# A graph layer that picks its winning edges by ranking lists: VectorE does all own chunks and lists first and folds 16 of 52 narrow tiles

## The chip, the cores and the metric

One Trainium2 chip. The program runs on 8 cores, each with its own eighth of the target rows, and no core talks to another. The metric is the device time of the slowest core in microseconds, median of 3 runs. The profile is of one execution, on core 4, the slowest of it.

## The reference

```python
h = jnp.maximum(_layernorm(x, axis=-1), 0.0)             # x: 8192 x 128
proj = jnp.einsum('nf,hfo->hno', h, W)                    # 4 heads
scores = leaky_relu(s_src[:, :, None] + s_tgt[:, None, :], negative_slope=0.2)
attn = jax.nn.softmax(adj[None, :, :] + scores, axis=1)   # over the sources i of a target j
vals = jnp.einsum('hij,hjo->hio', attn, proj) + h[None]
x = x + elu(vals).mean(axis=0)
```

adj is 8192 x 8192 in float32, with a full diagonal and otherwise one entry in a thousand, of up to 1e9. Against entries of this size the scores are nothing, so that the softmax of a column j is one for the source i with the largest entry and zero for the rest. What has to be computed is which columns have their largest entry in which row of the core's own 1024, and then the sum of the h of these columns for each own row. The kernel does this with tests that are cheap, on the upper halves (bfloat16) of the entries, and settles what is near with float32 reads. A general path for other inputs stands behind a flag and isn't run here.

## The kernel before, in words

In a core's view the matrix is turned: a row of it is a column j, 8192 of them; its 8192 entries are cut in own (1024), first (2048), second (2048) and third (3072). A column stays in the race as long as its best own entry isn't beaten. Each stage asks this of those that are left:

- **own**: all 8192 rows of own_upper, 16 chunks of 1 MB (four tiles of 128 rows each). SyncE loads them in a ring of six; chunk n + 6 is issued when VectorE has read chunk n. VectorE folds each by half three times (own_halves, L738 to L742). Four chunks are a group g; mark_own (L788 to L804) finds each row's best own entry and marks those above a bound from the diagonal.
- **A list** is made of what is marked: scan on VectorE (L778), ranks by two small matmuls of TensorE (L568, L569), place on VectorE (L859 to L870; the large one, L867, builds one-hot rows), packing by TensorE (L573), decode on VectorE (L885 to L904). In decode L897 or L895 puts out the indices, which release GpSimd's gathers, and L904 the bounds, which release ScalarE's comparisons. One bank of PSUM and one set of buffers serve all lists, in the order LISTS_IN_ORDER.
- **first**: list own g gives 8 tiles of 128 rows. GpSimd gathers them from first_upper by an indirect DMA each (L478, 128 x 2048 bfloat16, 0.5 MB) in a ring of 21 slots; a gather waits until the tile 21 ahead of it has been used (semaphores narrow_sums and narrow_tops). ScalarE compares a tile with a sigmoid that sums over the row (compare_narrow, L660), or VectorE does it by folding the tile to its maximum (narrow_max, L922 to L928). mark_first (L813 to L820) judges the 8 tiles of a g and the second list is made from them.
- **second**: 5 tiles of each g, again narrow, gathered from second_upper. judge_second (L829 to L832) judges a g; two g together make a third list (keys_of, scan_keyed, place, decode).
- **third**: 8 tiles of each of two lists (deep, 128 x 3072) with a block of float32 and the row of x for each (blocks_x). compare_deep (L668) on ScalarE, deep_max (L934 to L942) on VectorE; locate (L1006), block_max, located and judge_deep on VectorE.
- then the tied row, the sums by one-hot matmuls on TensorE, the projection, the elu and the output.

In all there are 52 narrow tiles, numbered in the order NARROW, in which GpSimd gathers them and ScalarE takes them; NARROW_BY_VECTOR names those that VectorE folds. GpSimd's queue is written out by hand: the gathers by stage and group, and between them roots(k) (L516), the power -0.5 of a set of variances, which waits for VectorE (variances, L947 to L959). roots(1) stands ahead of the gathers of deep tiles 12 to 15. ScalarE's queue is written out too, with normalize(k) (L674), which waits for scales(k) of VectorE. VectorE's order is the list of calls at the end of its block. There mark_first(0) and mark_first(1) stand between the chunks of own groups 2 and 3, and wait there for ScalarE to have compared the tiles.

## Time and profile before

| what | us |
|---|---|
| median of 3 runs | 277.47 (276.25 to 278.41) |
| the profiled execution, slowest core | 276.75 |
| its span, first to last instruction, core 4 | 274.9 |
| spans of the eight cores | 266.7 to 274.9 |
| VectorE busy | 173.1 |
| ScalarE busy | 183.3 |
| GpSimd busy | 116.5 |
| TensorE busy | 44.2 |
| moved by DMA | 54.91 MB, mean 200 GB/s |

A duration is read from the profiled execution. Start times are from the start of its span. The profiled time has 1.85 us more than the span, which lie around it.

### The profile page before, as it was taken

Reading aid. Unit: us, or ns where it says so; the run is one execution under the profiler, and the core shown is the slowest. Engines: PE = TensorE matmul, PEld = TensorE weight load, DVE = VectorE, ACT = ScalarE, POOL = GpSimd, SP = SyncE. Lnnn points to the kernel's source line nnn. Section 1 sums busy time; section 2 is a strip of 40 time slices with the busy share of each in tenths; the row PEclk is TensorE's granted clock in tenths of the full one; section 3 lists DMA queues with packets and bytes.
Section 4 is the critical chain, followed back from the end, with each engine's and each line's share of the span. In section 5 each row is a group of like instructions: output and inputs, shape, how many; then the busy total and the mean of one; then the engine's idle time right before and its main releaser. Section 6 shows DMA issues by size and latency. Waiting matters only on the chain.

```text
span 274.9 us, 1541 instructions; the slowest of 8 cores (266.7 to 274.9 us)
## 1 busy us (share of the span) xinstructions
PE 44.2 (16%) x229; PEld 25.2 (9%) x229; DVE 173.1 (63%) x573; ACT 183.3 (67%) x184; POOL 116.5 (42%) x165
## 2 busy tenths in 40 slices
PE   0500010100000010010000000001620810029780
PEld 0100000000000000010000000001200600025330
DVE  0637999920009999983569810634999728968493
ACT  5998000544489999699999499999487661044450
POOL 8400038255000515787502777770665710250072
PEclk9999999999999999999999999999975575557997
DMA  7999999999992373999930699993582850040002
GB/s 194 290 239 285 309 324 316 347 325 322 328 321 83 113 222 111 258 315 299 288 146 0 146 275 304 299 320 135 139 221 69 219 192 0 0 131 16 2 24 63
DMA packets 16165, 54.91 MB, mean 200 GB/s; under 512 B 3415, under 2 KB 6021, under 8 KB 14040
## 3 DMA queue, kind: packets, MB, share of 16 engines
q0 software_dynamic: 11040, 36.61, 44.7%
q1 hardware_dynamic: 3392, 17.30, 19.7%
q10 hardware_dynamic: 1716, 0.82, 1.3%
q14 instruction: 13, 0.11, 0.2%
q8 instruction: 4, 0.07, 0.1%
HBM read 63.93 MB, written 0.52 MB: 234 GB/s over the span
## 4 chain that ended last, share of the span: by engine, by line
DVE 34%; issue 25%; ACT 14%; DMA 13%; POOL 9%; PE 2%; another core or an unknown queue 1%; SPq 0%; DVEq 0%; POOLq 0%
ACT arena L660 13%; POOL arena L478 8%; DMA arena<-own_upper 7%; DVE arena L867 3%; DVE arena L738 3%; DMA arena<-first_upper,arena 3%; DMA arena<-blocks_x,arena 2%; DVE arena L740 2%; DVE arena L1075 2%; DVE arena L1193 1%; DVE arena L947 1%; DMA arena<-own_x,arena 1%; DVE arena L742 1%; DVE arena L934 1%; POOL arena L516 1%
## 5 line engine op out<-in xcount | busy, mean ns | idle before, releaser
L660 ACT ACTIVATE arena<-arena 128x2048 bf16<-128x2048 bf16 x49 | 102.0, 2082 | 15.8 <-DMA arena<-first_upper,arena 15.3
L478 POOL DMA_INDIRECT arena<-first_upper,arena x32 | 35.2, 1099 | 47.6 <-DVE arena L897 39.0
L668 ACT ACTIVATE arena<-arena 128x3072 bf16<-128x3072 bf16 x12 | 35.2, 2938 | 10.6 <-DMA arena<-third_upper,arena 10.6
L478 POOL DMA_INDIRECT arena<-second_upper,arena x20 | 22.3, 1116 | 30.2 <-DVE arena L897 24.5
L738 DVE TENSOR_TENSOR arena<-arena 128x2048 bf16<-128x2048 bf16 x16 | 19.7, 1229 | 14.9 <-DMA arena<-own_upper 14.9
L674 ACT ACTIVATE arena<-arena 128x128 f32<-128x128 f32 x25 | 10.0, 480 | 19.0 <-DVE arena L963 15.1
L516 POOL TENSOR_TENSOR arena<-arena 128x8 f32<-128x8 f32 (+1 forms) x4 | 5.7, 1434 | 39.5 <-DVE arena L959 39.5
L478 POOL DMA_INDIRECT arena<-blocks_x,arena x17 | 18.8, 1106 | 8.1 <-issue 8.1
L478 POOL DMA_INDIRECT arena<-third_upper,arena x16 | 16.8, 1048 | 12.8 <-DVE arena L895 8.4
L813 DVE TENSOR_TENSOR arena<-arena 128x8 f32<-128x8 f32 x4 | 0.7, 168 | 31.1 <-ACT arena L660 31.1
L867 DVE TENSOR_TENSOR arena<-arena 128x2048 bf16<-128x2048 uint32 (+2 forms) x11 | 19.3, 1751 | 0.0
L687 ACT ACTIVATE arena<-arena 128x1024 f32<-128x1024 f32 x19 | 18.2, 1043 | 0.0
L568 PE MATMUL bank<-arena 128*128 128x17 bf16 (+1 forms) x9 | 1.7, 194 | 101.3 <-DVE arena L778 94.6
L660 ACT ACT_TABLE_LOAD x1 | 1.3, 1283 | 24.3 <-DMA arena<-first_upper,arena 24.3
L581 PE MATMUL bank<-arena 128*128 128x256 f32 x32 | 12.9, 589 | 21.8 <-ACT arena L674 21.8
L573 PE MATMUL bank<-arena 128*128 128x40 bf16 (+2 forms) x132 | 6.1, 194 | 52.3 <-DVE arena L870 52.3
L581 PEld LDWEIGHTS bank<-arena 128*128 128x128 f32 x32 | 9.8, 315 | 25.0 <-DVE arena L1055 14.0
L740 DVE TENSOR_TENSOR arena<-arena 128x1024 bf16<-128x1024 bf16 x16 | 11.2, 698 | 0.5
L922 DVE TENSOR_TENSOR arena<-arena 128x1024 bf16<-128x1024 bf16 x3 | 2.1, 693 | 14.9 <-DMA arena<-second_upper,arena 13.7
L568 PEld LDWEIGHTS bank<-arena 128*128 128x128 bf16 x9 | 0.9, 105 | 104.0 <-DVE arena L778 97.2
L600 PE MATMUL bank<-arena 128*128 128x512 f32 x16 | 9.7, 754 | 3.4 <-DVE arena L1146 3.4
L552 POOL TENSOR_TENSOR arena<-arena 128x256 f32<-128x256 f32 x6 | 4.4, 728 | 12.9 <-DVE arena L1193 12.9
(204 smaller groups left out, 216.8 us busy)
## 6 DMA issues: line engine op xcount, KB each, us to landing
arena<-own_upper SPq DMA_DIRECT2D x16, 1024.0 KB, 22.2
arena<-x ACTq DMA_DIRECT2D x1, 512.0 KB
arena<-first_upper,arena POOLq DMA_INDIRECT x32, 10.3
out<-arena SPq DMA_DIRECT2D x4, 128.0 KB, 2.2
arena<-second_upper,arena POOLq DMA_INDIRECT x20, 7.1
arena<-blocks_x,arena POOLq DMA_INDIRECT x17, 6.0
arena<-W ACTq DMA_DIRECT2D x1, 256.0 KB, 24.0
arena<-third_upper,arena POOLq DMA_INDIRECT x16, 6.5
```

Of the source, the lines that this page charges most:

```text
L478: pool.indirect_dma_start(to, None, rows, bass.IndirectOffsetOnAxis(index, 0), bounds_check=last, oob_is_err=False).then_inc(landed, 16)
L516: pool.tensor_tensor(rstd[k], var[k], power[k], ALU.pow).then_inc(n_std, 1)
L573: mm = pe.matmul(slots_ps[:, 0:slots * c], at_lo[:, t, :], carried_of(tiles, slots, c)[:, t].rearrange("p k c -> p (k c)"), start=(t == 0) ...
L581: pe.matmul(agg_ps[at // 512][:, at % 512:at % 512 + SPAN], h_of[n], hot[n], start=(n < TT and at % 512 == 0 and n % WITHIN == 0), stop=(n ...
L600: pe.matmul(v_ps[t][:, :], ident, h_part[:, t, :].unsqueeze(1).to_broadcast([P, H, F]), start=True, stop=True)
L660: act.activation(ring_n[k % RN], ring_n[k % RN], ACT.Sigmoid, bias=start[:, n:n + 1], scale=scale[:, n:n + 1].bitcast(F32), accum_out=reac ...
L668: act.activation(third[n], third[n], ACT.Sigmoid, bias=from_d[:, n:n + 1], scale=scale_d[:, n:n + 1].bitcast(F32), accum_out=reach_d[:, n: ...
L674: ins = act.activation(h, rows, ACT.Relu, bias=nmr[k][:, i:i + 1], scale=rstd[k][:, i:i + 1])
L687: act.activation(ring_n[b].bitcast(F32), zero.to_broadcast([P, WIDE // 2]), ACT.Copy).then_inc(c_ring, 1)
L738: dve.tensor_tensor(half_1, rows[:, :, 0:w], rows[:, :, w:2 * w], ALU.max).then_inc(a_top, 1)
L740: step(dve.tensor_tensor(half_2, half_1[:, :, 0:w // 2], half_1[:, :, w // 2:w], ALU.max))
L867: step(dve.tensor_tensor(at_lo[:, 0:tiles, :], lo_i[:, 0:tiles].unsqueeze(2).to_broadcast([P, tiles, P]), iota_lo.unsqueeze(1).to_broadcas ...
```

## The change

- LISTS_IN_ORDER: all own lists, then all first, then the two second, then the tied one.
- VectorE: after own group 1 the chunks, marks and lists of groups 2 and 3 follow with no judged list among them. Then for each g the tiles of the next group are folded and its list is made.
- NARROW and GpSimd: first 0, 1, 2, second 0, first 3, second 1, 2, 3. roots(0) goes behind the gathers of deep tiles 0 and 1.
- ScalarE: all narrow tiles, then deep tiles 0 and 1, then normalize(0).
- VectorE folds 16 narrow tiles and not 3: two or three in each turn but the first.
- decode("second") comes directly behind its place; judge_own stands ahead of the folds of second 2 and 3.

```diff
@@ -149,7 +149,7 @@
     CLEARED_BY_POOL = (0, 1)
 
 
-    NARROW = (("first", 0), ("first", 1), ("second", 0), ("first", 2), ("second", 1), ("first", 3), ("second", 2),
+    NARROW = (("first", 0), ("first", 1), ("first", 2), ("second", 0), ("first", 3), ("second", 1), ("second", 2),
               ("second", 3))
     SIZE = {"first": FT, "second": ST}
     STARTS, at = {}, 0
@@ -158,8 +158,9 @@
         at += SIZE[turn[0]]
     NN = at
     assert NN == NG * (FT + ST)
-    NARROW_BY_VECTOR = {STARTS["first", 3] + 2,
-                        STARTS["second", 3] + 1, STARTS["second", 3] + 3}
+    VECTOR_OF = {("first", 0): (), ("first", 1): (4, 7), ("first", 2): (1, 4, 6), ("first", 3): (1, 4, 6),
+                 ("second", 0): (1, 3), ("second", 1): (1, 3), ("second", 2): (1, 3), ("second", 3): (1, 3)}
+    NARROW_BY_VECTOR = {STARTS[turn] + i for turn, own in VECTOR_OF.items() for i in own}
     DEEP_BY_VECTOR = {3, 7, 11, 14}
     DEEP_AHEAD = 2
     SUMMED_BY_VECTOR = {5, 7}
@@ -353,8 +354,8 @@
             ident=ident, x_own=x_own, h_own=h_own, x=x, out_t=out_t, rows=(rest0, rest1, own_x[:, 0:OWN])))
 
 
-        LISTS_IN_ORDER = [("own", 0), ("own", 1), ("first", 0), ("own", 2), ("first", 1), ("own", 3), ("first", 2),
-                          ("second", 0), ("first", 3), ("second", 1), ("tied", 0)]
+        LISTS_IN_ORDER = [("own", g) for g in range(NG)] + [("first", g) for g in range(NG)]
+        LISTS_IN_ORDER += [("second", l) for l in range(NP)] + [("tied", 0)]
         TILES = {"own": GT, "first": FT, "second": PAIR * ST, "tied": ND}
         SLOTS = {"own": FT, "first": ST, "second": TT, "tied": 1}
         CARRIED = {"own": C, "first": C, "second": C, "tied": 2}
@@ -522,14 +523,14 @@
                 pool.wait_ge(c_ring, RN - len(CLEARED_BY_POOL) + 1)
                 gather_first(0)
                 gather_first(1)
+                gather_first(2)
                 gather_second(0)
-                gather_first(2)
+                gather_first(3)
                 gather_second(1)
-                gather_first(3)
+                gather_second(2)
+                gather_second(3)
+                gather_deep(range(0, DEEP_AHEAD))
                 roots(0)
-                gather_second(2)
-                gather_deep(range(0, DEEP_AHEAD))
-                gather_second(3)
                 gather_deep(range(DEEP_AHEAD, TT))
                 gather_deep(range(TT, ND))
                 roots(2)
@@ -689,12 +690,10 @@
                         act.wait_ge(l_diag, 16)
                         act.activation(bound, diag_sb, ACT.Copy, scale=BELOW_STEP, bias=-GAP * BELOW_STEP).then_inc(c_own, 1)
                 act.activation(blocks, zero.unsqueeze(2).to_broadcast([P, ND, P + F]), ACT.Copy).then_inc(c_ring, 1)
-                for what, g in NARROW[0:6]:
+                for what, g in NARROW:
                     compare_narrow(what, g)
+                compare_deep(range(0, DEEP_AHEAD))
                 normalize(0, [h_own[:, t, :] for t in range(OT)], [x_own[:, t, :] for t in range(OT)])
-                compare_narrow(*NARROW[6])
-                compare_deep(range(0, DEEP_AHEAD))
-                compare_narrow(*NARROW[7])
                 compare_deep(range(DEEP_AHEAD, TT + 3))
                 normalize(1, h_of[0:TT], h_of[0:TT])
                 compare_deep(range(TT + 3, ND))
@@ -1098,49 +1097,51 @@
                     place("own", g - 1)
                     own_halves(g, 1)
                     decode("own", g - 1)
-                    if g >= 2:
-                        mark_first(g - 2)
                     own_halves(g, 2)
-                    if g >= 2:
-                        place("first", g - 2)
                     own_halves(g, 3)
-                    if g >= 2:
-                        decode("first", g - 2)
                     mark_own(g)
                 place("own", NG - 1)
                 decode("own", NG - 1)
-                mark_first(2)
-                place("first", 2)
-                decode("first", 2)
+
+                def fold(*turns):
+                    for what, g in turns:
+                        for i in VECTOR_OF[what, g]:
+                            narrow_max(STARTS[what, g] + i)
+
+                def next_list(g):
+                    mark_first(g)
+                    place("first", g)
+                    decode("first", g)
+
+                next_list(0)
+                fold(("first", 1))
+                next_list(1)
+                fold(("first", 2))
+                next_list(2)
+                fold(("second", 0), ("first", 3))
+                next_list(3)
                 keys_of(0)
                 judge_second(0)
+                fold(("second", 1))
                 judge_second(1)
                 scan_keyed(0)
                 flag_second(0)
                 place("second", 0)
+                decode("second", 0)
                 weights()
                 dve.wait_ge(l_x, 16)
                 variances(0, [x_own[:, t, :] for t in range(OT)], OT)
-                decode("second", 0)
-                for k in range(STARTS["first", 3], STARTS["first", 3] + FT):
-                    if k in NARROW_BY_VECTOR:
-                        narrow_max(k)
-                mark_first(3)
-                place("first", 3)
                 judge_own()
+                fold(("second", 2), ("second", 3))
                 scales(0)
-                decode("first", 3)
-                for k in range(STARTS["second", 2], NN):
-                    if k in NARROW_BY_VECTOR:
-                        narrow_max(k)
                 keys_of(1)
                 judge_second(2)
                 judge_second(3)
                 scan_keyed(1)
                 flag_second(1)
                 place("second", 1)
+                decode("second", 1)
                 spread()
-                decode("second", 1)
                 dve.wait_ge(n_h, 1)
                 step(dve.tensor_scalar(h_part, h_own, PART, PART, ALU.mult, ALU.add))
                 dve.tensor_scalar(w_part, w_sb, PART, None, ALU.mult).then_inc(e_part, 1)
```

VectorE, before: behind the decode of own list 1 (L904 is its last instruction) stands the judgement of first 0 (L813 to L820, a whole mark_first), and only then the next own chunk (L738).

```order
84 L904 TENSOR_SCALAR arena<-arena 128x8
85 L813 TENSOR_TENSOR arena<-arena 128x8
86 L814 SCALAR_TENSOR_TENSOR arena<-arena 128x8
87 L815 SCALAR_TENSOR_TENSOR arena<-arena 128x8
88 L778 SCALAR_TENSOR_TENSOR arena<-arena 128x8
89 L817 TENSOR_TENSOR arena<-arena 128x8
90 L818 TENSOR_TENSOR arena<-arena 128x8
91 L820 SCALAR_TENSOR_TENSOR arena<-arena 128x8
92 L738 TENSOR_TENSOR arena<-arena 128x2048
```

VectorE, now, at the same place (its lines have a number one lower, so L903 is that L904, L737 that L738, L787 the first of mark_own):

```order
84 L903 TENSOR_SCALAR arena<-arena 128x8
85 L737 TENSOR_TENSOR arena<-arena 128x2048
86 L739 TENSOR_TENSOR arena<-arena 128x1024
87 L741 TENSOR_TENSOR arena<-arena 128x512
88 L737 TENSOR_TENSOR arena<-arena 128x2048
89 L739 TENSOR_TENSOR arena<-arena 128x1024
90 L741 TENSOR_TENSOR arena<-arena 128x512
91 L787 TENSOR_TENSOR arena<-arena 128x1024
```

The judgement has gone from here; the next two chunks and the mark of own group 2 follow the decode directly.

VectorE, now, behind the decode of first list 0 (L903): two narrow tiles of first 1 are folded (L921 to L927 is one), then first 1 is judged (L812).

```order
179 L903 TENSOR_SCALAR arena<-arena 128x5
180 L921 TENSOR_TENSOR arena<-arena 128x1024
181 L923 TENSOR_TENSOR arena<-arena 128x512
182 L925 TENSOR_REDUCE arena<-arena 128x1
183 L927 TENSOR_SCALAR arena<-arena 128x1
184 L921 TENSOR_TENSOR arena<-arena 128x1024
185 L923 TENSOR_TENSOR arena<-arena 128x512
186 L925 TENSOR_REDUCE arena<-arena 128x1
187 L927 TENSOR_SCALAR arena<-arena 128x1
188 L812 TENSOR_TENSOR arena<-arena 128x8
```

Before, no fold stood ahead of the first two judgements of second.

GpSimd, before, from the first narrow gather on (L478 is a gather, L516 is roots):

```order
60 L478 DMA arena<-first_upper,arena 128x2048 x16
61 L478 DMA arena<-second_upper,arena 128x2048 x5
62 L478 DMA arena<-first_upper,arena 128x2048 x8
63 L478 DMA arena<-second_upper,arena 128x2048 x5
64 L478 DMA arena<-first_upper,arena 128x2048 x8
65 L516 TENSOR_TENSOR arena<-arena 128x8
66 L478 DMA arena<-second_upper,arena 128x2048 x5
67 L478 DMA arena<-third_upper,arena 128x3072
68 L478 DMA arena<-blocks_x,arena 128x256
```

GpSimd, now (L479 is a gather, L517 is roots):

```order
86 L479 DMA arena<-first_upper,arena 128x2048 x24
87 L479 DMA arena<-second_upper,arena 128x2048 x5
88 L479 DMA arena<-first_upper,arena 128x2048 x8
89 L479 DMA arena<-second_upper,arena 128x2048 x15
90 L479 DMA arena<-third_upper,arena 128x3072
91 L479 DMA arena<-blocks_x,arena 128x256
92 L479 DMA arena<-third_upper,arena 128x3072
93 L479 DMA arena<-blocks_x,arena 128x256
94 L517 TENSOR_TENSOR arena<-arena 128x8
```

first 2 has moved ahead of second 0, all of second ahead of the deep tiles, and roots(0) behind the first two of these.

## Rows read from the trace of the kernel before

**Rows 1.** Windows of core 4: length, busy (count) by engine, PEclk, DMA share, GB/s

```profile
57.00:82.00 25.00, 0.00 (x0) 0.00 (x0) 0.00 (x0) 13.65 (x13) 7.44 (x8) 1.00 0.98 324
82.00:168.00 86.00, 5.09 (x88) 3.70 (x88) 62.10 (x226) 79.24 (x83) 44.18 (x40) 1.00 0.65 192
168.00:208.00 40.00, 7.13 (x22) 3.26 (x22) 24.30 (x100) 34.38 (x27) 21.91 (x22) 0.94 0.75 228
```

**Rows 2.** Timeline of VectorE, its waits: start, duration, instruction, [idle before it]

```profile
82.48 0.17 DVE L813 TENSOR_TENSOR arena<-arena 128x8 f32<-128x8 f32 x1 [25.55 <-ACT arena L660]
...
129.21 0.17 DVE L813 TENSOR_TENSOR arena<-arena 128x8 f32<-128x8 f32 x1 [4.54 <-ACT arena L660]
...
139.53 0.17 DVE L829 SCALAR_TENSOR_TENSOR arena<-arena 128x5 bf16<-128x5 f32 x1 [4.17 <-ACT arena L660]
...
173.14 0.69 DVE L922 TENSOR_TENSOR arena<-arena 128x1024 bf16<-128x1024 bf16 x1 [13.75 <-DMA arena<-second_upper,arena]
```

**Rows 3.** DMA issues from 50 to 68: the last own chunk, median us to landing

```profile
arena<-own_upper SPq DMA_DIRECT2D x1, 1024.0 KB, 21.2
```

**Rows 4.** Costliest groups of the page: busy, mean ns, idle before and its main releaser

```profile
L660 ACT ACTIVATE arena<-arena 128x2048 bf16<-128x2048 bf16 x49 | 102.0, 2082 | 15.8 <-DMA arena<-first_upper,arena 15.3
L478 POOL DMA_INDIRECT arena<-first_upper,arena x32 | 35.2, 1099 | 47.6 <-DVE arena L897 39.0
```

**Rows 5.** Timeline of VectorE from 43 to 57: starts of own mark, chunks, placement, decode

```profile
43.16 0.69 DVE L788 TENSOR_TENSOR arena<-arena 128x1024 bf16<-128x1024 bf16 x1
...
46.98 1.27 DVE L738 TENSOR_TENSOR arena<-arena 128x2048 bf16<-128x2048 bf16 x1
...
49.39 0.16 DVE L859 SCALAR_TENSOR_TENSOR arena<-arena,bank 128x16 uint32<-128x16 f32 x1
...
53.17 1.22 DVE L738 TENSOR_TENSOR arena<-arena 128x2048 bf16<-128x2048 bf16 x1
...
55.49 0.19 DVE L885 CAST arena<-bank 128x40 bf16<-128x40 f32 x1
...
56.77 0.17 DVE L904 TENSOR_SCALAR arena<-arena 128x8 f32<-128x8 f32 x1
```

**Rows 6.** Timeline of VectorE: starts of keys_of, weights, decode of second 0, a fold

```profile
134.44 0.17 DVE L749 TENSOR_SCALAR arena<-arena 128x10 uint32<-128x10 bf16 x1
...
143.97 1.28 DVE L975 TENSOR_TENSOR arena<-arena,bank 128x512 f32<-128x512 f32 x2
...
149.10 0.19 DVE L885 CAST arena<-bank 128x40 bf16<-128x40 f32 x1
...
150.87 0.69 DVE L922 TENSOR_TENSOR arena<-arena 128x1024 bf16<-128x1024 bf16 x1
```

**Rows 7.** Timeline of VectorE: a fold, what follows it, and a stall

```profile
176.46 0.69 DVE L922 TENSOR_TENSOR arena<-arena 128x1024 bf16<-128x1024 bf16 x1 [1.13 <-issue]
...
178.56 0.16 DVE L749 TENSOR_SCALAR arena<-arena 128x10 uint32<-128x10 bf16 x1
...
188.51 0.24 DVE L865 TENSOR_TENSOR arena<-arena 128x80 f32<-128x80 uint32 x1 [1.85 <-remote]
```

**Rows 8.** The chain that ended last, in order of time: locates and roots(1)

```profile
194.97 2.25 DVE arena L1006 x16
...
208.20 1.67 POOL arena L516
```

**Rows 9.** Timeline of GpSimd: two gathers beside VectorE's work, and a late one

```profile
40.78 2.02 POOL L478 DMA_INDIRECT arena<-first_upper,arena  x1 [0.30 <-issue]
...
43.11 0.99 POOL L478 DMA_INDIRECT arena<-first_upper,arena  x1 [0.30 <-issue]
...
184.18 1.01 POOL L478 DMA_INDIRECT arena<-blocks_x,arena  x1 [0.31 <-issue]
```

**Rows 10.** DMA issues of the page: gathers, median us from issue to landing

```profile
arena<-first_upper,arena POOLq DMA_INDIRECT x32, 10.3
...
arena<-blocks_x,arena POOLq DMA_INDIRECT x17, 6.0
```

## The prediction

> **What bounds the kernel now.** I began with the busy time by stretch. From 57 to 82 VectorE does nothing (0.00, x0) while the transfers run at 324 GB/s; from 82 to 168 the share of the transfers falls to 0.65 and the rate to 192 GB/s, and no engine but ScalarE is near full (79.24 of 86) [rows 1]. So from 57 on neither the transfers nor VectorE is the limit; an order is. VectorE's waits come next: 25.55 us before the first judgement of a first list, 4.54 and 4.17 at two later ones, 13.75 for a narrow tile at 173.14 [rows 2]. The first is the costly one: it stands in VectorE's queue ahead of six own chunks, and the last of these, issued at 54.4, lands 21.2 us later [rows 3], at about 76. All of them lie in SBUF while VectorE waits. Last come the costliest groups: ScalarE's 49 narrow comparisons at 2.08 us, and GpSimd, which stood idle 47.6 us before the gathers of first, 39.0 of it for VectorE's lists [rows 4]. The chain is: lists of VectorE, gathers of GpSimd, comparisons of ScalarE, and again lists.
>
> **The change: own chunks and lists first.** VectorE is at 56.77 + 0.2 = 57.0 in both kernels when the new order begins [rows 5]. Left of the own part are six chunks (2.32 from 53.17 to 55.49 and 2.41 from 46.98 to 49.39: 2.35 each, 14.1), two marks (43.16 to 46.98, 3.8: 7.6), two placements (49.39 to 53.17, 3.8: 7.6), two decodes (55.49 to 57.0, 1.5: 3.0), and some 0.9 in which VectorE waits for TensorE to pack the last list, an estimate (a decode with nothing ahead of it) [rows 5]. 57.0 + 33.2 = 90.2. The chunks are there in time: the last is read at about 78. The third own list leaves at 57.0 + 3 x 2.35 + 2.35 + 3.8 + 3.8 + 0.7 = 74.7, and GpSimd now has it right behind the sixteen gathers it has issued, so that the transfers don't pause at 82.
>
> **Judged lists.** One costs 129.21 to 134.44, 5.2 [rows 2, 6]; four make 20.8. This is a loss at the first of them: it begins at 90.2 and not at 82.48, and the gathers of second(0) begin at about 94.4. What covers this is first(2), already gathered: eight tiles for ScalarE.
>
> **Folds.** A tile costs VectorE 176.46 to 178.56, 2.10 [rows 7], and ScalarE 2.08 [rows 4]. Thirteen tiles move: 27 us come off ScalarE and 27 go onto VectorE, which had 48 of waits in rows 2. Ten folds stand ahead of the first key step (21.0), two ahead of judge_second(1) (4.2), four ahead of the second key step (8.4).
>
> **The sum along VectorE.** 90.2 + 20.8 + 21.0 = 132.0. Keys and the judgement of second(0) are seven small instructions, 0.9 (estimate: 0.08 to 0.2 from start to start): 132.9. Two folds: 137.1. Judgement, scan and placement (139.53 to 143.97, 4.4): 141.5; packing not covered, 0.7 (estimate): 142.2; decode (149.10 to 150.87, 1.8): 144.0, with the third list out at 143.3. Weights and variances (143.97 to 149.10, 5.1): 149.1 [rows 2, 6]. judge_own 0.7, four folds 8.4, then keys to decode once more, 7.8: 166.0. Spread and the quarters, 1.4: 167.4. From the first locate to roots(1), which starts as soon as VectorE has the variances of the eight listed rows, it is 194.97 to 208.20, 13.2 [rows 8]: 180.6. One stall like the 1.85 at 188.51, where VectorE waited for nothing of the kernel [rows 7], I take once: 182.5.
>
> **The sum along GpSimd.** A gather costs 1.01 + 0.31 = 1.32 [rows 9]. From 143.3 four gathers: 148.6. roots(0) now stands behind them, waits for the variances at 149.1 and takes 1.67 with 0.1 ahead of it and 0.2 behind, 2.0 [rows 8]: 151.1. Twelve more gathers: 166.9; the last, a block, starts at 165.6 and lands 6.0 later [rows 10], 171.6. locate of that one (0.3) and the rest of the 13.2 without its 2.25 of locates: 182.8. That is later than 182.5, so it decides: roots(1) starts at 182.8 and not at 208.20, 25.4 earlier. Behind them stand the same eight gathers, the same judgements, the tied row and the projection; I keep them at their length. If TensorE meets the end with another granted clock, this is worth 2 us either way, an estimate.
>
> Profiled time 276.75 - 25.4 = 251.4; the median of before is 0.7 above its profiled time: **252.1 us**.
>
> **Does ScalarE keep up?** It ends first(0) by 82.4 in both [rows 2]. Then come 6, 5, 3, 5, 3, 3 and 3 tiles at 2.08. The tightest place is the last tile of first(3): GpSimd issues five of second(0) from 94.4 and eight of first(3) behind them, the last at about 110; 10.3 later [rows 10] it is 120, and ScalarE has it at 122.5. VectorE asks at 132.0 - 5.2 = 126.8: 4 us of slack. Slots: second(2) needs a tile folded at 118, and is issued at about 118. normalize(0) waits on ScalarE until 158.2 with deep tiles 2 to 6 behind it (four at about 3 us, done by 174); their judgement is at 184. Hidden; if that cover goes, each us counts fully.
>
> **The transfers.** From 82 to 208 the kernel moves 192 x 86 + 228 x 40 = 25.6 MB [rows 1]. The new one has to move this less four deep tiles with blocks (some 2.8 MB), so 22.8 MB, from 82 to 171.6: 254 GB/s. At 324 it takes 70 of these 90 us.
>
> **A rule weighed.** The gathers from 43 to 50 keep 0.99 while VectorE folds chunks without a pause, but that of 40.78 took 2.02 [rows 5, 9]. The Trainium skill says (SBUF — State Buffer, Who interferes with whom) that a VectorE instruction with two SBUF inputs contends with a GpSimd one that reads SBUF, and that one of them is fully blocked until the other ends. By the row at 43 the folds cost gathers nothing and the sum stays 252; by this rule a gather can wait for every fold it meets, and the sum would be that of rival 4.
>
> **Rivals.**
> 1. The transfers bound it. For: 228 GB/s is the mean from 168 to 208 [rows 1]. Against: that has pauses, and 57 to 82 has 324. At 228, 22.8 MB take 100 us: blocks at 182, roots(1) at 193, 15 us gained: 262.
> 2. Waits return to VectorE. For: 4 us of slack at first(3), and landings of 10.3 are a median. Each us late counts. Taking the two middle waits of before, 4.54 + 4.17 = 8.7 [rows 2]: 261.
> 3. The gain is hidden: what matters is when second(0) is listed, and this is 3 us later. ScalarE would then starve behind first(2) as long as before. Against: the DMA engines and VectorE have room. 277.
> 4. Slower: GpSimd's gathers are held up by VectorE, which now never pauses. With pitch p, GpSimd alone puts roots(1) at 94.4 + 43p + 2.0 + 6.0 + 0.3 + 10.9 = 113.6 + 43p (28 narrow gathers and 16 deep). At 1.32 that is 170, covered. At 2.02 + 0.3 = 2.32 [rows 9] it is 213.4, 5.2 late, and the eight gathers behind add 8.0: 291. It turns slower at p = 2.06.
>
> Bounds of what no row shows: a fold next to running gathers costs between 2.1 and 2.1 + 1.0 (what 40.78 lost), so 0 to 13 us; I take 0, the nearer row. A stall costs 0 to 4.
>
> **How the numbers follow.** Forecast 0.70 (own range 248 to 257), rival 1 0.11, rival 2 0.10, rival 3 0.05, rival 4 0.04. A difference within 1% can't be told from none here. Faster by over 1%: 0.70 + 0.11 + 0.10 = 0.91; same 0.05 (rival 3); slower 0.04. The range 247 to 262 takes in rivals 1 and 2.
>
> **What would show it.** Right: no wait of VectorE at about 57; own part ends near 90; VectorE nearly full from 57 to 167; third lists at 143 and 165 (before 150 and 193); gathers at 1.3; the transfers' share above 0.85 from 82 to 168; last eight gathers from about 185. Wrong: waits of 4 us and more before the judgements (rival 2), landings far over 10 us with a share near 1 (rival 1), GpSimd at pitch 2 (rival 4).

## The result, and the profile after

The changed kernel takes 269.97 us (median of 4 runs, 267.77 to 271.20), the kernel before 277.94 beside it on the same chip (276.25 to 283.16): a ratio of 0.973, with a 95% interval of 0.968 to 0.978. In some executions of any kernel here the cores of one die take longer at a lower granted clock; ratios leave such executions out, medians keep them. The forecast was 252.1 and the range 247 to 262. The profiled execution took 267.77 us. The first view is the span of each core.

```profile
core: us from the first to the last instruction, mean granted TensorE clock
core 0: 251.1 us, clock 0.904
core 1: 266.0 us, clock 0.916
core 2: 257.2 us, clock 0.919
core 3: 263.2 us, clock 0.910
core 4: 253.9 us, clock 0.901
core 5: 253.9 us, clock 0.909
core 6: 254.3 us, clock 0.897
core 7: 251.4 us, clock 0.910
```

Core 0 spans 251.1 us and core 1 266.0, with the same instructions and a higher clock. Before, all eight lay within 266.7 to 274.9. So two questions stand: did the schedule come out on core 0, and what happens on cores 1 and 3?

Core 0, busy time by stretch (columns as in [rows 1], which they answer to):

```profile
57.00:82.00 25.00, 0.94 (x18) 0.73 (x18) 23.90 (x49) 16.68 (x17) 14.43 (x13) 1.00 1.01 326
82.00:105.00 23.00, 2.15 (x38) 1.58 (x38) 19.59 (x79) 21.64 (x22) 13.10 (x12) 1.00 0.85 251
105.00:125.00 20.00, 0.61 (x10) 0.42 (x10) 18.30 (x52) 14.87 (x13) 15.68 (x15) 1.00 0.99 317
125.00:168.00 43.00, 2.55 (x36) 1.91 (x36) 38.40 (x150) 33.88 (x35) 24.28 (x22) 1.00 0.67 226
```

VectorE (the third pair) is busy 23.90 of 25 us behind 57 and 38.40 of 43 behind 125: it is full, as forecast. From 82 to 168 the transfers of core 0 run at 254 GB/s, which the forecast had for 82 to 171.6, at a share of 0.79, where it had named more than 0.85 as a sign of being right. The two rows of GpSimd on core 0 that end the two chains of the forecast, from the timeline (start, duration, and the idle time before it with its releaser), are the roots, with the last block of the first list between them:

```profile
150.34 1.69 POOL L517 TENSOR_TENSOR arena<-arena 128x8 f32<-128x8 f32 x1 [0.84 <-DVE arena L958]
...
165.43 1.01 POOL L479 DMA_INDIRECT arena<-blocks_x,arena  x1 [0.30 <-issue]
...
183.60 1.68 POOL L517 TENSOR_TENSOR arena<-arena 128x8 f32<-128x8 f32 x1 [3.22 <-DVE arena L958]
```

The forecast had this block's gather at 165.6 and roots(1) at 182.8.

The same windows on core 1:

```profile
82.00:105.00 23.00, 2.16 (x38) 1.58 (x38) 19.61 (x78) 23.00 (x23) 10.70 (x11) 1.00 0.92 288
105.00:125.00 20.00, 0.60 (x10) 0.42 (x10) 9.96 (x33) 18.47 (x19) 10.41 (x11) 1.00 0.98 317
125.00:168.00 43.00, 1.38 (x22) 0.95 (x22) 39.14 (x131) 24.24 (x22) 21.96 (x21) 1.00 0.55 180
168.00:200.00 32.00, 7.54 (x22) 3.40 (x22) 19.68 (x82) 23.70 (x22) 15.17 (x15) 0.91 0.54 171
```

Up to 105 VectorE's work is the same. Then VectorE is busy 9.96 us of 20 where core 0 has 18.30. Its timeline there:

```profile
108.94 0.69 DVE L925 TENSOR_REDUCE arena<-arena 128x1 f32<-128x512 bf16 x1
110.67 0.27 DVE L927 TENSOR_SCALAR arena<-arena 128x1 f32<-128x1 f32 x1 [1.04 <-DVE arena L925]
110.86 0.69 DVE L921 TENSOR_TENSOR arena<-arena 128x1024 bf16<-128x1024 bf16 x1
112.88 0.43 DVE L923 TENSOR_TENSOR arena<-arena 128x512 bf16<-128x512 bf16 x1 [1.33 <-DVE arena L921]
114.33 0.69 DVE L925 TENSOR_REDUCE arena<-arena 128x1 f32<-128x512 bf16 x1 [1.03 <-DVE arena L923]
115.79 0.27 DVE L927 TENSOR_SCALAR arena<-arena 128x1 f32<-128x1 f32 x1 [0.77 <-DVE arena L925]
...
120.89 0.18 DVE L777 TENSOR_TENSOR_SCAN arena<-arena 128x8 bf16<-128x8 bf16 x1 [3.97 <-remote]
```

The first reduction ends at 109.63, and what needs only its result starts at 110.67. One instruction follows another after 1.4 to 2.0 us (112.88, 114.33, 115.79), though each is as long as ever. Neither TensorE nor ScalarE nor a transfer is named: the releaser is VectorE's own instruction before. The longest gap is the 3.97 us ahead of the scan at 120.89, which the profile puts down to "remote", another core; the kernel has no such wait, and the scan needs only VectorE's own instructions at 116.6 to 116.8. A second such stretch, at the locates of the third rows, is put down to "issue", with no semaphore at all:

```profile
183.90 0.35 DVE L1005 SCALAR_TENSOR_TENSOR arena<-arena 128x128 f32<-128x128 f32 x1 [1.91 <-issue]
...
185.20 0.35 DVE L1005 SCALAR_TENSOR_TENSOR arena<-arena 128x128 f32<-128x128 f32 x1 [0.40 <-issue]
186.67 0.08 DVE L1005 DVE_READ_ACCUMULATOR arena<-arena 128x1 f32 x1 [1.11 <-issue]
188.12 0.35 DVE L1005 SCALAR_TENSOR_TENSOR arena<-arena 128x128 f32<-128x128 f32 x1 [1.37 <-issue]
```

I call such a stretch a stall and measure it by adding up VectorE's gaps over 0.3 us that are put down to issue, to itself or to another core. The measure has a flaw: on some cores the profile also puts a plain wait for ScalarE or a transfer down to issue. Such a gap shows when the other cores wait as long ahead of the same instruction, and it is named below where it matters. In this execution there is none: core 1 has 9.1 us at 110 to 122 and 10.6 at 176 to 190, 20.1 in all with small ones; core 3 has 14.8, core 2 8.3, and the others 1.0 at most. Beside the stall GpSimd and ScalarE of core 1 go on at their pace (a gather each 1.26 us, a comparison in 2.08). The last gather of the train starts at 117.12, so that the gap up to 120.89 is mostly behind it, with the transfers still running. On core 1 the third lists come at 153.1 and 175.4 (144.1 and 166.4 on core 0) and roots(1) at 201.9. The kernel before has some 4 us of stalls on cores 4, 5 and 7 of its profile, at 175 to 189 us, and none on the others, when four gaps of 1.8 to 13.1 us are left out that stand where the other cores wait for ScalarE or a tile. The forecast had taken the 1.85 of [rows 7]; there VectorE also waited some 40 us for ScalarE.

### The profile page after: what moved, and what is told of

The parts are those of the page before. It is cut to its first block, busy times and chain, and to the rows that moved or that the text cites. A ratio compares the mean times of both kernels' runs of the same rounds, so it can differ in the third digit from the quotient of the medians.

```text
span 266.0 us, 1612 instructions; the slowest of 8 cores (251.1 to 266.0 us)
## 1 busy us (share of the span) xinstructions
PE 43.2 (16%) x229; PEld 24.3 (9%) x229; DVE 200.6 (75%) x625; ACT 156.7 (59%) x158; POOL 113.7 (43%) x191
## 4 chain that ended last, share of the span: by engine, by line
DVE 70%; DMA 10%; issue 9%; POOL 4%; PE 3%; another core or an unknown queue 1%; ACT 0%; SPq 0%; DVEq 0%; POOLq 0%
DMA arena<-own_upper 8%; DVE arena L866 6%; DVE arena L737 6%; DVE arena L925 5%; DVE arena L921 4%; DVE arena L739 3%; DVE arena L923 3%; POOL arena L479 3%; DVE arena L741 2%; DVE arena L869 2%; DVE arena L946 2%; DVE arena L789 2%; DVE arena L927 2%; DVE arena L1074 2%; DVE arena L1194 2%
## 5 line engine op out<-in xcount | busy, mean ns | idle before, releaser
L661 ACT ACTIVATE arena<-arena 128x2048 bf16<-128x2048 bf16 x36 | 75.0, 2085 | 25.1 <-DMA arena<-first_upper,arena 13.7
L479 POOL DMA_INDIRECT arena<-first_upper,arena x32 | 34.7, 1083 | 48.6 <-DVE arena L896 40.8
L479 POOL DMA_INDIRECT arena<-second_upper,arena x20 | 20.7, 1037 | 30.9 <-DVE arena L896 16.5
L737 DVE TENSOR_TENSOR arena<-arena 128x2048 bf16<-128x2048 bf16 x16 | 19.7, 1230 | 15.3 <-DMA arena<-own_upper 15.2
L517 POOL TENSOR_TENSOR arena<-arena 128x8 f32<-128x8 f32 (+1 forms) x4 | 5.7, 1434 | 35.7 <-DVE arena L958 35.7
L479 POOL DMA_INDIRECT arena<-third_upper,arena x16 | 16.5, 1034 | 9.8 <-DVE arena L894 5.9
L479 POOL DMA_INDIRECT arena<-blocks_x,arena x17 | 17.5, 1029 | 7.0 <-issue 7.0
L582 PE MATMUL bank<-arena 128*128 128x256 f32 x32 | 11.5, 537 | 25.0 <-ACT arena L675 25.0
L925 DVE TENSOR_REDUCE arena<-arena 128x1 f32<-128x512 bf16 x16 | 11.0, 686 | 1.5 <-DVE arena L923 1.0
L739 DVE TENSOR_TENSOR arena<-arena 128x1024 bf16<-128x1024 bf16 x16 | 11.1, 694 | 0.5
L582 PEld LDWEIGHTS bank<-arena 128*128 128x128 f32 x32 | 8.8, 284 | 27.8 <-DVE arena L1054 17.1
L1005 DVE SCALAR_TENSOR_TENSOR arena<-arena 128x128 f32<-128x128 f32 x16 | 5.1, 353 | 8.2 <-issue 4.3
L921 DVE TENSOR_TENSOR arena<-arena 128x1024 bf16<-128x1024 bf16 x16 | 11.0, 686 | 0.3 <-DVE arena L903 0.3
## 6 DMA issues: line engine op xcount, KB each, us to landing
arena<-W ACTq DMA_DIRECT2D x1, 256.0 KB, 24.5
```

What stands on the lines that cost most here:

```text
L479: pool.indirect_dma_start(to, None, rows, bass.IndirectOffsetOnAxis(index, 0), bounds_check=last, oob_is_err=False).then_inc(landed, 16)
L582: pe.matmul(agg_ps[at // 512][:, at % 512:at % 512 + SPAN], h_of[n], hot[n], start=(n < TT and at % 512 == 0 and n % WITHIN == 0), stop=(n ...
L661: act.activation(ring_n[k % RN], ring_n[k % RN], ACT.Sigmoid, bias=start[:, n:n + 1], scale=scale[:, n:n + 1].bitcast(F32), accum_out=reac ...
L737: dve.tensor_tensor(half_1, rows[:, :, 0:w], rows[:, :, w:2 * w], ALU.max).then_inc(a_top, 1)
L739: step(dve.tensor_tensor(half_2, half_1[:, :, 0:w // 2], half_1[:, :, w // 2:w], ALU.max))
L921: step(dve.tensor_tensor(rows[:, 0:w], rows[:, 0:w], rows[:, w:2 * w], ALU.max))
```

## The experiments

The labels' numbers are their order. Each of these groups ran on one chip: x1 to x4, x5 to x8, x9 to x12, x13 to x17. The kernel before took 277.57, 278.84 and 277.88 us beside the first three groups, 276.22 beside x13 and x14 and 277.25 beside x15 to x17.

**The parts of the change: x1, x2.** x1_order has the new order and three folds:

```diff
-    VECTOR_OF = {("first", 0): (), ("first", 1): (4, 7), ...
+    VECTOR_OF = {turn: () for turn in NARROW}
+    VECTOR_OF.update({("first", 3): (2,), ("second", 3): (1, 3)})
```

> The new order alone, VectorE folding 3 narrow tiles as before. Theory A (VectorE is held up in stretches of dense transfers in which its steps come 0.7 to 1.5 us apart, and this costs only where VectorE is the bound): ScalarE is then the bound with 49 tiles, the slowest core at 262 to 270, the undisturbed ones at 258 to 264, and the spread between the cores shrinks to under 8 us, as stalls fall into waits. Rival B (the stalls come at a fixed place of VectorE's instruction stream): the stalls move with the place, and the spread stays at 10 us and more. Rival C (the new order as such, more gathers in flight at once, makes VectorE slow): stalls at 109 to 122 on cores 1 to 3 as in the changed kernel.

Measured 267.43 us (266.02 to 268.47), ratio 0.962 [0.953, 0.970], spans 259.6 to 265.3. The order alone gives all that the change gives. Undisturbed cores take 10 us more than with the 16 folds (259.6 to 265.3 against 251.1 to 254.3), but no core is late. By the measure above cores 1 and 3 stall 17.4 and 13.8 us; of these, 11.05 and 11.11 are one gap ahead of the judgement of first 1. Core 1, and core 0 at the same instruction:

```profile
115.15 0.17 DVE L812 TENSOR_TENSOR arena<-arena 128x8 f32<-128x8 f32 x1 [11.05 <-issue]
113.43 0.17 DVE L812 TENSOR_TENSOR arena<-arena 128x8 f32<-128x8 f32 x1 [11.00 <-ACT arena L661]
```

All eight cores wait 11.0 to 11.2 us there, so this is the wait for ScalarE. What is left as stalls is 6.3 us on core 1, at 120 to 129, and 2.7 on core 3, beside waits for ScalarE of 30 and 37 us (35 to 42 on the others). While VectorE waits, a stall couldn't be seen: the two small ones cost nothing, and what else would have come in the time of the waits is hidden in them.

x2_folds has the 16 folds in the order of before, each turn's folds ahead of the list that needs them:

```diff
+                        fold(("first", g - 2))
...
+                fold(("second", 0), ("first", 2))
```

> The 16 folds alone, in the order of before (own chunks behind judged lists). If the folds are what pays, 262 to 268; by my forecast's reasons VectorE still waits 22 to 25 us at 57, so that at most the 9 us of its middle waits go: 266 to 272. Theory A: a spread of cores between that of before (7) and of the changed kernel (15). Rival C: no stalls here, as the order is that of before.

Measured 286.66 us (285.69 to 288.97), ratio 1.030 [1.022, 1.038]: slower, where the expectation had it faster. In the old order VectorE still waits at 57 to 82 (busy 1.08 of 25 us), and the folds push its later lists back. On core 0 the first roots, for which GpSimd's gathers wait, start at 159.0 against 146.7 in the kernel before, and roots(1) at 214.4 against 203.05. Folds take work from ScalarE, but here VectorE's lists were what the gathers waited for. There are stalls in this order too, 5.0 us on core 1 and 3.0 on core 3, at 193 to 199, though none at 105 to 125: against rival C, they don't need the new order.

**What a stall is: x3 to x6, x11.** All start from the changed kernel. x3_shift puts 48 memsets of one element at the head of VectorE's queue:

```diff
+                for k in range(48):
+                    dve.memset(agg[:, 512 + k:513 + k], 0.0)
```

> The changed kernel with 48 instructions of one element each put at the head of VectorE's queue, while it waits for the first own chunk. Theory A (stalls go by the time and the transfers): nothing moves, stalls again from 109 to 122 on cores of the first die, 268 to 271. Rival B (fixed place in the instruction stream): the stalls stand 48 instructions earlier in the work, that is before 105, or are gone; the time moves by more than 3 us.

Measured 270.38 us (266.54 to 273.53). The stalls stay at 107 to 129 and 178 to 195 us: they aren't tied to a place in the stream of instructions. Here core 0 has 16 us of them as well.

x4_one_reduce makes a fold one reduction over 2048 columns (half as many instructions):

```diff
-                    step(dve.tensor_tensor(rows[:, 0:w], rows[:, 0:w], rows[:, w:2 * w], ALU.max))
...
+                    step(dve.tensor_reduce(top[:, n:n + 1], rows, AX.X, ALU.max))
```

> The changed kernel with a narrow fold as one maximum over 2048 entries and its scaling, two instructions with one wait between them and not four with three. Alone it is some 2.2 + 0.27 us against 2.1, so 16 of them cost +4 us where nothing stalls: the undisturbed cores at 255 to 258. Theory A: a stretch of stall has fewer steps to hold up, so cores 1 and 3 gain 3 to 6 us there, and the slowest is at 263 to 268. Rival B and C: the slowest goes up with the rest, 272 to 275.

Measured 266.68 us (263.06 to 268.88), ratio 0.952 [0.939, 0.965]. Core 3 still stalls 13.5 us, core 1 6.2. A fold takes 2.28 us and the scaling here, not 2.10 in all, so that undisturbed cores span 254 to 257. Fewer instructions may help cores 1 and 3 a little; they don't cure it.

x5_half_rows gathers 1024 of the 2048 columns of each narrow row:

```diff
-                        gather(ring_n[k % RN], rows, idx[:, n:n + 1], n_in[k % RN])
+                        gather(ring_n[k % RN][:, 0:WIDE // 2], rows, idx[:, n:n + 1], n_in[k % RN])
```

> The changed kernel with gathers of 1024 columns for each narrow tile and not 2048: half the bytes of all 52 narrow gathers, the same number of instructions on every engine (half the columns of the first and second parts are left out of the judgement). Theory A (dense transfers hold VectorE up): no stalls at 105 to 125, cores 1 and 3 as the others, the slowest at 250 to 258. Rival C (the number of gathers that GpSimd has out, or its work beside VectorE's folds): stalls as in the changed kernel, 9 to 14 us on cores 1 and 3, the slowest at 264 to 270. Rival D (cores 1 and 3 are slower whatever runs): the same.

With half of each row left unread the flag is set and the general path runs (11,670 us), so only the trace ahead of it tells something. Core 1, the window of 105 to 125 us:

```profile
105.00:125.00 20.00, 0.28 (x5) 0.13 (x2) 10.02 (x34) 19.06 (x20) 11.38 (x12) 1.00 0.59 158
```

The transfers' share is 0.59 at 158 GB/s where it was 0.98 at 317, and VectorE is as idle as before: stalls of 9.4 us on core 1 and 8.9 on core 3, none on the others. My first theory, that full transfers hold up what VectorE needs, falls. Nor does it look like the number of gathers in flight: on core 1 at 95 to 118 us the median gather of second lands after 3.5 us here and 5.9 us in x15 below, which doesn't stall. With 1.27 and 1.83 us from one to the next that is about three in flight in both, an estimate.

x6_train puts 32 memsets of one element, which wait for nothing, ahead of next_list(2), where the stall is:

```diff
+                for k in range(32):
+                    dve.memset(agg[:, 512 + k:513 + k], 0.0)
                 next_list(2)
```

> The changed kernel with 32 one-element instructions without any wait put between the folds of first 2 and the judgement of first 2, where the stalls are on cores 1 and 3. Without a stall they take about 2 us. Theory A1 (in a stall VectorE gets its instructions late): the train is spread out on cores 1 and 3, 0.3 us and more from one to the next, 10 us or more in all. Theory A2 (in a stall the semaphore that one step sets for the next comes late): the train runs at full rate, 0.06 us apart, also inside a stall, and only steps with a wait are late.

One execution: 270.34 us. VectorE's timeline on core 3:

```profile
116.44 0.06 DVE L1121 MEMSET arena<- 128x1 f32 x1 [0.42 <-issue]
117.89 0.06 DVE L1121 MEMSET arena<- 128x1 f32 x1 [1.39 <-issue]
119.34 0.06 DVE L1121 MEMSET arena<- 128x1 f32 x1 [1.40 <-issue]
120.80 0.06 DVE L1121 MEMSET arena<- 128x1 f32 x1 [1.39 <-issue]
121.53 0.07 DVE L1121 MEMSET arena<- 128x1 f32 x2 [0.67 <-issue]
122.26 0.27 DVE L1121 MEMSET arena<- 128x1 f32 x17 [0.67 <-issue]
```

Memsets of 0.06 us that wait for nobody start 1.45 us apart, then 0.73, and from 122.26 on 17 of them run in 0.27 us. So it isn't semaphores or operands. Instructions reach VectorE late, or it is kept from starting them; the runs don't tell these apart, and I call them late instructions. In this train the stretch ends at a time, with 20 memsets still to come that then run at full rate.

Blocks of instructions that are late from memory would be a cause close at hand. The trace shows these transfers too, as queues of kind "instruction": on cores 1 and 3 of the changed kernel no packet of them moves from 101 to 143 us, over the whole first stretch, and core 0, without a stall, has none from 98 to 134 either. So the instructions weren't waited for from memory in that stretch.

x11_late puts 32 memsets of 512 elements, one after the other, at the head of the queue:

```diff
+                for k in range(32):
+                    dve.wait_ge(v_step, steps[0])
+                    step(dve.memset(agg[:, 512:1024], 0.0))
```

> The changed kernel with 32 memsets of 512 elements, one after the other, at the head of VectorE's queue: VectorE's work is put off by up to 20 us. Theory T (the late instructions come by the clock, wherever the work stands): on cores 1 and 3 they stay at 105 to 125 us. Theory S (they belong to a state of the work, lists judged and narrow tiles gathered): they move by as much as the first list moves, to 115 to 145 us. Time 275 to 290 us in both.

One execution: 272.38 us, less than expected, as the work is put off by only 6 us (the first own list comes at 44 and not at 38). On cores 1 and 3 the first stall is now at 121 to 135 us, the second, on core 3, at 181 to 195. The first has moved by 11 us or more and the work by 6, so they don't keep to the clock; that they follow the work is the better reading, though not to the microsecond. What moves along are GpSimd's trains of gathers, 1.26 to 1.3 us apart: the one at 95 to 117 us on core 1 of the changed kernel stands at 102 to 131 here, the one for the third rows at 157 to 192 instead of 154 to 186.

**Trains of gathers: x13, x14.** Both add an operation of GpSimd behind gathers:

```diff
+                def pause():
+                    pool.wait_ge(c_pad, pauses[0])
+                    pool.tensor_tensor(pad, pad_1, pad_1, ALU.pow).then_inc(c_pad, 1)
+                    pauses[0] += 1
...
                         gather(ring_n[k % RN], rows, idx[:, n:n + 1], n_in[k % RN])
+                        if k >= 8:
+                            pause()
```

> The changed kernel with a power of 128x8 (1.7 us) on GpSimd behind each narrow gather from the ninth on, so that those gathers stand some 3 us apart instead of 1.3. Theory G (a close train of GpSimd's gathers makes VectorE's instructions late on cores 1 and 3, at whatever number of bytes): the first stretch of late instructions is gone or under 2 us on both cores. Theory N (GpSimd has nothing to do with it): a stretch of 7 to 12 us stays on cores 1 and 3, at 105 to 135 us. The time says nothing, since the gathers come later: 290 to 320 us.

> The same pause behind each gather of a third row and of a block alone, the narrow ones as in the changed kernel. Theory G: the first stretch stays (7 to 12 us on cores 1 and 3 at 105 to 125 us) and the second, at 175 to 195 us, is gone. Theory N: both stay, 15 to 25 us in all on cores 1 and 3. Time 290 to 330 us.

One execution each: 306.54 and 311.04 us. With the narrow gathers apart (x13) no core has a stall over 1.2 us in all, with the transfers' share at 0.46 to 0.60 from 105 to 125, as on the cores of x5 that did stall (0.57 and 0.59). With only the deep gathers apart (x14) the first stretch stays (9.2 us on core 5, 8.5 on core 7, both at 112 to 124) and the second is gone. On this chip it is cores 5 and 7, not 1 and 3. In x13 VectorE is busy only 12 to 15 of these 20 us, since it waits for tiles, and waits can hide a stall. So the pause is made short.

**A short pause, and the same chip as control: x15 to x17.** x15_short_pause is x13 with a power of 128x1; x17_again is the changed kernel itself; x16_nine_short_pause is x15 with the nine folds of x7 (below).

```diff
-    PAD = 8
+    PAD = 1
```

> The changed kernel with a power of 128x1 (0.57 us) on GpSimd behind each narrow gather from the ninth on: these stand 1.9 to 2.0 us apart. Theory G (it is the pace of 1.3 us over a long train): the first stretch of late instructions shrinks below 4 us on every core, while the second, in the train for the third rows, stays on two cores. The gathers of a list of eight take 5 us longer, of which VectorE waits for some 3 to 6: 262 to 270 us. Rival (any pace brings the stretches, x13 only moved them out of the busy time): 8 to 12 us stay on two cores and the time is 272 to 280 us.

> The changed kernel once more, beside the two others on the same chip: 266 to 272 us; late instructions of 15 to 25 us in all on two cores of one die, under 3 us on most others.

> Nine folds and the same short pause. Theory G: no first stretch, but nine folds hid it already, and what the slower gathers add is what is seen: 256 to 264 us. Rival (the stretch still costs with nine folds): below 254 us.

x17 took 267.80 us (265.50 to 270.76), x15 262.69 (261.19 to 265.27), x16 261.18 (260.69 to 261.62). Each of x15's four executions is below each of x17's; against the kernel before, which took 275.28 to 282.85 on this chip, x15, x16 and x17 count as unclear at 2%. VectorE of core 5 in x17, window of 105 to 125 us (stalls 17.7 us in all):

```profile
105.00:125.00 20.00, 0.61 (x10) 0.43 (x10) 9.92 (x35) 16.80 (x17) 10.18 (x11) 1.00 0.94 293
```

and in x15:

```profile
105.00:125.00 20.00, 0.61 (x10) 0.42 (x10) 18.23 (x55) 13.87 (x15) 17.82 (x22) 1.00 0.87 236
```

9.92 us busy become 18.23, though GpSimd now does more (17.82 against 10.18). The gathers there, from GpSimd's timeline on core 7 of x15:

```profile
108.70 1.04 POOL L490 DMA_INDIRECT arena<-first_upper,arena  x1 [0.19 <-issue]
109.77 0.58 POOL L483 TENSOR_TENSOR arena<-arena 128x1 f32<-128x1 f32 x1
110.53 1.04 POOL L490 DMA_INDIRECT arena<-first_upper,arena  x1 [0.17 <-issue]
```

At 1.83 us apart instead of 1.26 the first stretch is gone on all cores; the largest stall left is 1.9 us. The second is gone as well, against theory G, since the deep gathers still stand 1.3 apart there. So x14's missing second stretch can't be put down to the pace of its deep gathers. Spans are 255.5 to 261.0 us (x17: 250.7 to 264.8): the pause costs cores without stalls some 7 us, and the slowest core ends 4 earlier. With nine folds there was less to spare, and x16 is 5 us above x7 (on another chip).

**How many folds: x7, x10, and in pairs: x8, x9.** x7_nine_folds:

```diff
+    VECTOR_OF = {("first", 0): (), ("first", 1): (7,), ("first", 2): (4, 6), ("first", 3): (4, 6),
+                 ("second", 0): (3,), ("second", 1): (3,), ("second", 2): (3,), ("second", 3): (3,)}
```

> The changed kernel with 9 narrow tiles folded by VectorE and not 16 (of 3 one or two fewer in each turn). 7 x 2.1 us come off VectorE and 14.6 go onto ScalarE. Theory A: stalls of cores 1 and 3 fall partly into VectorE's waits for ScalarE; undisturbed cores at 254 to 260, the slowest core at 262 to 266, better than 3 folds (267) and than 16 (270). If the folds themselves bring on the stalls, their sum falls in proportion, to some 10 us on core 1 and 8 on core 3.

Measured **256.00 us** (254.40 to 256.66), ratio 0.918 [0.913, 0.924], spans 247.8 to 254.9: the best version. Core 1 still stalls 12.2 us at 111 to 128, but the other cores have 4 to 11 us of waits for ScalarE and core 1 has 1.9, so most of the stall takes the place of waits, and core 1 spans 251.7 like the rest. The expectation had 262 to 266. The second stretch doesn't show.

x10_twelve has three more, at second 0, second 2 and second 3:

> Twelve folds, one by one. Theory (stalls fall into the waits that are left): each fold beyond nine takes 2.1 us of VectorE and 2.1 us of the waits for ScalarE; three more leave 1 to 2 us of those waits, so that a stall of 10 us on core 1 mostly reaches the end: 258 to 264 us, core 1 or 3 the longest by over 5 us. Rival (the second stretch of late instructions at 175 to 190 us, absent with nine folds, comes with the number of folds in the second lists only): the two stretches come apart, and the time stays at 256 to 258 us.

Measured 264.05 us (262.89 to 266.55), ratio 0.954 [0.946, 0.962]: the time that the theory had. Cores 0 and 4 to 7 span 247.4 to 251.6, cores 1, 2, 3 258.9 to 262.0 with 14 to 23 us of stalls, the second stretch among them. By count of folds, 3, 9, 12, 16: 267.4, 256.0, 264.1, 270.0 us (on different chips).

The slack shows from 60 to 170 us: there VectorE of an undisturbed core waits for ScalarE and transfers 33 to 38 us with three folds, 5 to 14 with nine, 5 to 7 with twelve, and not at all with sixteen (gaps over 0.3 us). So twelve leave more of the waits for ScalarE (3 to 5 us there) than the 1 to 2 of the theory, and the stalls are longer than in x7: how much of the 8 us is less slack and how much are more stalls isn't separated. And on undisturbed cores the folds beyond nine bring nothing: 247.8 to 254.9 with nine, 247.4 to 251.6 with twelve, 251.1 to 254.3 with sixteen.

x8_paired (16 folds) and x9_nine_paired run two folds at a time, step by step:

```diff
+                        for k, (rows, *_) in zip(two, of):
+                            dve.wait_ge(n_in[k % RN], 16 * (k // RN + 1))
+                            step(dve.tensor_tensor(rows[:, 0:w], rows[:, 0:w], rows[:, w:2 * w], ALU.max))
```

> The changed kernel with the folds done two at a time, step by step in turn, so that each step's wait is for the instruction before the last. Theory A1 (instructions come late): as many instructions, the same stalls, 267 to 270. Theory A2 (semaphores between steps come late): a stall inside folds costs half, 2 to 4 us off on cores 1 and 3, 264 to 268. Undisturbed cores 0.5 to 1 us better.

> Nine folds, two at a time interleaved where two stand together. Theory (the slowest core sets the time, late instructions of VectorE on cores 1 and 3 cost what its waits don't take up): nine folds left about 7 us of waits for ScalarE, so each core has room already, and the pairing (4 pairs, about 1 us each) takes off at most 2 us: 253 to 257 us, ratio 0.91 to 0.925. Rival (VectorE's own work still sets the end with nine folds): 4 us less, 251 to 253 us.

x8: 263.40 us (261.64 to 267.19), ratio 0.944 [0.938, 0.951], below both theories. The traced execution is the longest: core 1 spans 265.4 with 22.9 us in the measure of stalls, core 3 256.3, the others 245.7 to 249.6. In the other three executions cores 1 and 3 span 256.8 to 262.9 and the others 243.5 to 252.7, some 4 less than unpaired, where 0.5 to 1 was expected; so this time doesn't tell the theories apart. x9: 258.34 (256.06 to 264.54), the lower two at 256.06 and 256.19, nothing gained over x7. Its cores 1 and 3 have 13 and 16 us of stalls and span 253.0 and 254.2: on the chip of x10, nine folds take up most of such stalls.

**The place of the roots: x12.** x7 with the old place:

```diff
                 gather_second(1)
+                roots(0)
                 gather_second(2)
                 gather_second(3)
                 gather_deep(range(0, DEEP_AHEAD))
-                roots(0)
```

> Nine folds, but GpSimd's first variance roots stand ahead of the last two second gathers, as in the kernel before. Theory (GpSimd's queue is what sets the last gathers): GpSimd waits near 125 to 150 us for VectorE's variances, and 16 gathers of 1.3 us are issued behind it instead of ahead, so that the second roots start near 195 us instead of 183: 264 to 270 us. Rival (the place of the roots is without effect, the gain is VectorE's order alone): 255 to 258 us.

Measured 279.62 us (275.02 to 280.52) against 256.00. The lowest of x12 is 19 us above x7's median and 21 above its lowest, so the place costs some 19 us. Cores 4 to 7 say much the same: they don't stall in either kernel and span 265.2 to 272.5 us against 247.8 to 254.9. GpSimd on core 0:

```profile
119.06 0.99 POOL L479 DMA_INDIRECT arena<-second_upper,arena  x1 [0.30 <-issue]
149.77 1.69 POOL L517 TENSOR_TENSOR arena<-arena 128x8 f32<-128x8 f32 x1 [29.73 <-DVE arena L958]
151.65 1.07 POOL L479 DMA_INDIRECT arena<-second_upper,arena  x1 [0.19 <-issue]
```

29.73 us of waiting for a variance, with ten narrow gathers behind it that x7 issues at about 120 to 140. It cost more than the 264 to 270 expected (roots(1) starts at 201.47, not near 195): this one line is worth most of what the change with nine folds gains (22.8 us).

## Why the prediction was wrong

- **VectorE's own part, lists, folds: right.** No wait at 57, full to 167, third lists at 144.1 and 166.4 on core 0 (forecast 143.3 and 165.2). A fold costs 2.1 us beside gathers too; the upper bound of 3.1 wasn't needed.
- **GpSimd's sum: right.** Pitch 1.30, last block of the first list at 165.43 (165.6), roots(1) at 183.60 on core 0 (182.8). Cores 0 and 7 span 251.1 and 251.4; the forecast's span was 249.6 (251.4 less the 1.85 around it). Without stalls the slowest would be core 6 at 254.3, an estimate: 4.7 over the forecast, and inside the range.
- **The step that failed: the term for stalls, "between 0 and 4", taken once at 1.85.** They are 20.1 us on core 1 and 14.8 on core 3, and the time is the slowest core's. 1.85 was one gap of one core of a kernel whose VectorE waited 40 us for ScalarE. Core 1 spans 14.9 more than core 0; that is less than 20.1, since it had less to wait for later (7.9 us of ScalarE and transfers against 12.5).
- **The slack.** The forecast took "VectorE nearly full" as the aim, and the change leaves no wait from 60 to 170 us. Nine folds leave 5 to 14, and stalls of 12 to 16 us (x7, x9) cost 0 to 5 us. With three folds the stalls that can be seen are small (6.3 and 2.7), so that x1 doesn't show what a long one costs.
- **The folds.** The prediction moved thirteen tiles because VectorE had 48 us of waits, and had no term for how many of them pay. Beyond nine folds in all, undisturbed cores gain nothing (x10 and the change beside x7).
- **Rival 2 gave 261 with waits for data; they didn't come** (behind 50 us, in waits of over 0.9 us, core 1 waited 6.1 us for transfers and 1.8 for ScalarE). Rival 1: core 0 moved 317 GB/s at a share of 0.99 with VectorE busy 18.30 of 20 us. Rival 3: roots(1) starts 19 us earlier on core 0 than in the kernel before (203.05). Rival 4: gathers kept their 0.99 us; if the two engines meet, it is VectorE that is held up.
- **Direction and 0.91 for faster: right**; the range wasn't, since none of its bounds came from a view of all cores.

Open is by what way VectorE's instructions come late. The runs exclude the bytes of the transfers (x5; as far as landings show, the number of gathers in flight too), semaphores (x6) and a place in the stream (x3), and the trace excludes blocks of instructions fetched late. For the first stretch they show that it goes when the narrow gathers stand 1.83 us apart (x15 beside x17, on one chip; x13 and x16 agree). They don't show that pace alone brings it: cores 5 and 7 of the changed kernel have 23 gathers 1.26 us apart at 95 to 125 us and no stall. Nor do they show what brings the second stretch, which x7 and x15 lack with deep gathers at 1.3 us, while x12 has it with nine folds (7 to 16 us on cores 1 to 3). Which two cores it meets on which chip stays open as well.

## What to carry to other kernels

Before filling the last waits of an engine, look at all cores: a schedule without slack takes most of every disturbance of the unluckiest core, and 9 folds (256.0 us) beat 16 (270.0) though each fold was right by the sum; read, too, whether the work moved still pays on a core that nothing disturbs. In a queue written out by hand, look first at what stands behind an instruction that waits for another engine: the roots' place was worth some 19 us. And before a gap is counted by its label, compare it with the same instruction on the other cores: 11 us of "issue" in x1 were a wait for ScalarE.

## What the hardware showed that I hadn't expected

VectorE starts its instructions 0.73 and 1.45 us apart, for 8 to 19 us on end, in the middle of full work and even when they wait for nothing, while ScalarE and GpSimd of the same core run on. It happened mostly on cores 1 and 3 of three chips and on cores 5 and 7 of a fourth, in or just behind long trains of indirect gathers 1.26 to 1.3 us apart, at a transfer share of 0.98 and of 0.59 alike. With the narrow gathers 1.83 us apart no core lost more than 1.9 us. Other cores with the same trains at the same pace had none of it.
